# Decoder layer: the second layer norm's normalisation on VectorE in slot 15

### What does this kernel compute?

```python
def _layernorm(x, axis=-1, eps=1e-05):
    m = jnp.mean(x, axis=axis, keepdims=True)
    v = jnp.var(x, axis=axis, keepdims=True)
    return (x - m) / jnp.sqrt(v + eps)
...
    x = _layernorm(x + _L0_attn_ref(x, ...), axis=-1)
    x = _layernorm(x + _L0_xattn_ref(x, ctx_1024, ctx_1024, mask_Bx16xSxS2_ff0, ...), axis=-1)
    x = _layernorm(x + _L0_ffn_ref(x, L0_ffn_w_router, L0_ffn_w_block), axis=-1)
```

### What does the change do?

For the batches but the last, the four normalising operations of the second layer norm leave GpSimd's stream (slot 14) and stand in VectorE's stream in slot 15. The two operations of the reciprocal root stay on GpSimd in slot 14. The function on VectorE is the one that the last batch used, under a new name.

```diff
                     if T is not None and n == at.NORM2_AT:
                         if T.n < B - 1:
                             layer_norm_rstd(T, 2)
-                            normalise(T, 2, "x2")
...
-            def last_normalise(b, n, event):
+            def normalise_here(b, n, event):
                 for a in range(TB):
                     wait(dve, b, f"ln{n}_rstd")
                     v.tensor_scalar(y[:, a, :], y[:, a, :], mv[:, n - 1, a, 0:1], rstd[:, n - 1, a:a + 1],
...
-                    if T is not None and T.n == B - 1 and n == at.NORM2_AT:
-                        last_normalise(T, 2, "x2")
+                    if T is not None and n == (at.NORM2_AT if T.n == B - 1 else at.NORM2_AT + 1):
+                        normalise_here(T, 2, "x2")
...
                     if T is not None and T.n == B - 1 and n == at.NORM3_AT:
-                        last_normalise(T, 3, "out")
+                        normalise_here(T, 3, "out")
```

### What does the profiler show before the change?

How to read it: one execution, slowest core, us unless ns; L and a number is a source line. 1 busy time by engine, 2 the same in 40 slices (tenths; PEclk the granted TensorE clock), 3 DMA queues, 4 the chain that set the end, 5 groups by cost and what they waited for, 6 DMA issues and landing times.

```text
span 1426.2 us, 21413 instructions
## 1 busy us (share of the span) xinstructions
PE 1186.0 (83%) x7586; PEld 499.4 (35%) x7586; DVE 899.1 (63%) x2359; ACT 902.2 (63%) x1023; POOL 436.8 (31%) x506
## 2 busy tenths in 40 slices
PE   5686789888898889978888888988899888889764
PEld 2343333424333343423334243333434233323213
DVE  4637554667566765667566676677656675646655
ACT  5452666685656857667566857578576675656661
POOL 6234113512344222522236122442225222300120
PEclk9797799999999999999999999999999999999896
DMA  5004476474837656475645747376654756688710
GB/s 173 1 1 77 127 170 174 113 205 119 195 108 166 177 131 163 127 174 152 172 115 127 203 124 186 117 151 188 136 161 127 172 138 169 187 197 239 265 58 16
DMA packets 104893, 206.84 MB, mean 145 GB/s; under 512 B 10384, under 2 KB 66320, under 8 KB 104784
## 3 DMA queue, kind: packets, MB, share of 16 engines
q1 hardware_dynamic: 103696, 201.51, 54.3%
q0 software_dynamic: 1088, 3.93, 0.7%
HBM read 184.43 MB, written 20.97 MB: 144 GB/s over the span
## 4 chain that ended last, share of the span: by engine, by line
PE 54%; DVE 22%; ACT 9%; issue 8%; DMA 5%; POOL 2%; SPq 1%; DVEq 0%; ACTq 0%; POOLq 0%
PE psM L1565 18%; PE psO L1723 11%; PE psM L1576 7%; PE psM L1636 6%; PE psS L1702 5%; ACT ex L833 4%; PE psO L1684 4%; PE psS L1669 3%; ACT ex L825 2%; DMA scratch<-stag 2%; DVE mask_t L1007 2%; DMA mask_t<-mask_dram 2%; DVE stag L1111 2%; DVE work L1057 1%; DVE stag L1130 1%
## 5 line engine op out<-in xcount | busy, mean ns | idle before, releaser
L833 ACT ACTIVATE ex<-psS 128x1024 f32<-128x1024 f32 x512 | 507.9, 1025 | 282.8 <-PE psS L1702 281.3
L1723 PE MATMUL psO<-ex,vals 128*17 128x512 f32 x2048 | 280.5, 620 | 19.2 <-issue 8.3
L694 POOL TENSOR_SCALAR_AFFINE_SELECT ex<-ex 128x256 f32<-128x256 f32 (+1 forms) x224 | 112.1, 516 | 506.2 <-ACT ex L825 505.6
L1702 PE MATMUL psS<-q_st,k_st 64*128 64x512 f16 x1024 | 197.4, 397 | 38.8 <-ACT ex L833 36.9
L1007 DVE SCALAR_TENSOR_TENSOR mask_t<-mask_t 128x512 f32<-128x512 f32 x236 | 167.8, 713 | 64.6 <-DMA mask_t<-mask_dram 64.3
L825 ACT ACTIVATE ex<-psS 128x1024 f32<-128x1024 f32 x160 | 162.6, 1022 | 5.7 <-PE psS L1669 5.5
L1702 PEld LDWEIGHTS psS<-q_st,k_st 64*128 64x128 f16 x1024 | 46.3, 93 | 294.6 <-ACT ex L833 152.9
L1130 DVE CAST stag<-psM 128x512 f16<-128x512 f32 x64 | 44.1, 690 | 143.2 <-PE psM L1636 143.2
L1576 PE MATMUL psM<-ident,stag 128*128 128x128 f16 x1024 | 79.0, 229 | 61.1 <-DVE stag L1115 26.6
L1669 PE MATMUL psS<-q_st,k_st 128*128 128x384 f16 (+3 forms) x512 | 99.2, 309 | 23.6 <-ACT ex L825 15.6
L906 ACT ACTIVATE k_st<-psM 128x1024 f16<-128x1024 f16 x64 | 66.0, 1031 | 82.5 <-PE psM L1576 81.7
(11 more groups left out here) (145 smaller groups left out, 1787.6 us busy)
## 6 DMA issues: line engine op xcount, KB each, us to landing
mask_t<-mask_dram SPq DMA_DIRECT2D x236, 512.0 KB, 4.9
scratch<-stag SPq DMA_DIRECT2D x64, 256.0 KB, 3.2
k_st<-scratch SPq DMA_DIRECT2D x128, 128.0 KB, 6.3
q_st<-scratch SPq DMA_DIRECT2D x128, 128.0 KB, 4.0
q_st<-mask_dram SPq DMA_DIRECT2D x10, 512.0 KB, 6.7
k_st<-mask_dram SPq DMA_DIRECT2D x10, 512.0 KB, 6.3
xT<-xT_dram SPq DMA_DIRECT2D x8, 512.0 KB, 7.7
x_tok<-x_dram SPq DMA_DIRECT2D x8, 512.0 KB, 6.0
```

The costliest lines, as they stand in the source:

```text
L694: nc.gpsimd.affine_select(out=view, in_=view, compare_op=ALU.is_ge, fill=0.0, base=0, pattern=[[0, view.shape[1]], [1, P]], channel_multip ...
L833: nc.scalar.activation(ex2(g), pair(b, 2, g)[:, :], ACT.Exp, scale=DH ** -0.5).then_inc(sem["exps2"], 1)
L1702: i = mm(pair(b, 2, n)[:, j * BANK:(j + 1) * BANK], k_st[rows, h, kb * P:(kb + 1) * P], q_st[rows, h, :], start=True, stop=True)
L1723: ins = mm(psO[cross_side(b, q)][32 * stream:32 * stream + VW, :], vals2[:, kb, 2 * q + hh, :], ex2(2 * i + hh)[:, j * BANK:(j + 1) * BANK ...
```

### How fast was the old version?

| | before |
|---|---|
| time, median of 3 runs | 1427.95 us (1425.83 to 1428.91) |
| profiled execution | 1427.81 us |
| its span | 1426.2 us |
| PE busy | 1186.0 us, 83% |
| DVE busy | 899.1 us, 63% |
| ACT busy | 902.2 us, 63% |
| POOL busy | 436.8 us, 31% |
| chain that ended last, by engine | PE 54%, DVE 22%, ACT 9%, issue 8%, DMA 5%, POOL 2% |

### What was expected?

TensorE, with the VectorE work it waits for, was taken to set the pace in slots 14 to 18. A gain of 1 to 1.5 us against 0 to 1 us lost on VectorE gave 1427.0 us, range 1422.5 to 1430.0.

### Faster or slower?

The edit hardly moved the run time (-0.42%).

The changed kernel takes 1421.21 us (median of 13 executions, 1416.39 to 1430.62) against 1427.95 us (13 executions, 1424.46 to 1430.26): ratio 0.9958, 95% interval 0.9942 to 0.9974. It is faster by 0.42%. A second comparison further down gives 0.9973 (0.9961 to 0.9986). The executions of the changed kernel scatter more than those of the kernel before, and the one that was profiled first is its slowest, 1430.62 us with a span of 1429.0 us. So its trace shows what happens inside a turn, but not the gain of the whole.

The account below looks back on a forecast made before the run.

Parts of the forecast that it names:

- x2, the normalised y, would be early and the wait would go: TensorE's transposes of y: x2 there at about 355.4 instead of 359.5, removing at most 3.5 us of waits.
- VectorE's copy of psO, the sums of the value matmul, caps the gain at 0.3 to 0.5 us a turn: Value matmul behind the transposes: moves some 0.3 us, then waits for the copy; about 0.3 to 0.5 us per turn.
- 1 to 1.5 us together: Summed gain over the three turns in which TensorE waited for x2, at about 0.3 to 0.5 us each.
- 0 to 1 us lost: VectorE's net: four operations in slot 15 push the eviction by up to 0.45 us, less some tenths from SBUF sharing.
- The rival with every turn late by 0.6 us: Slot 15: late root in all seven turns pushes VectorE's later work 0.6 us each, 1432 us; slower by over 0.2%: 0.17.
- GpSimd's leaving the SBUF gives back some tenths: VectorE, once GpSimd's normalisation leaves the shared SBUF: should regain some tenths of a us.

Follow-up runs that it names:

- second comparison: The changed kernel run again without edits for a second trace, against 26 executions of the kernel before at 1427.88 us: 1424.09 us, ratio 0.9973.

### Why was the prediction wrong?

The forecast was 1427.0 us, between 1422.5 and 1430.0 us, most likely no change; measured were 1421.21 us, 0.42% faster (interval 0.26% to 0.58%), and in a second comparison 1424.09 us, 0.27% faster.

The main cause of the gain, as far as the traces show it, is that TensorE no longer waits for GpSimd's y at the transposes of slot 18, while GpSimd leaves VectorE alone there. This wins 0.5 us in a turn that has no half clock in slots 14 and 15: from the second residual (VectorE's add ahead of the second layer norm) to the router's transposes 21.49 to 21.50 us before, 20.96 to 20.99 us after. The half microsecond is still there 100 us later, when TensorE resumes behind its 2.62 us wait for VectorE's copy of x1T, the transposed first layer norm of a later batch: 100.09 us behind the residual before and 99.55 to 99.60 us after. With it the stretch of half clock at that wait came out short more often, 3.4 instead of 6.8 us: the long one stood in 3 of 5 such turns before and in none of 7 after. One turn with the long stretch needed 14.67 us from the end of the wait to the projection of the queries, one with the short stretch 13.36 us.

Which of the two it is goes with where the clock falls against TensorE's return. Over nine traces of the two kernels and their variants it was long in the seven turns in which the clock fell 0.52 to 1.04 us ahead of the return, and short in the 38 in which it fell at most 0.47 us ahead of it, or later. In turns without half clock in slots 14 and 15 the fall stayed 98.70 to 100.17 us behind the residual whatever the kernel, and the change brought the return forward.

Point by point:

- **That x2, the normalised y, would be early and the wait would go: right.** TensorE's 3.5 us of waiting for GpSimd's y were gone, and one operation took VectorE 0.408 us, where the forecast took 0.406 us. With the blocks shared out two to each engine, x2 was early too, the same half microsecond was won, and the kernel took 1423.60 us (ratio 0.9964).
- **That VectorE's copy of psO, the sums of the value matmul, caps the gain at 0.3 to 0.5 us a turn: right in the main.** 0.53 us came, of a wait of 1.16 us. The value matmul behind the transposes, which had no wait of its own in that turn, now waits 0.58 us. The profile puts this wait down to the exponentials, which end 0.09 us behind the copy, so the two hold it almost together. The copy itself stood 18.17 us behind the residual before in one of the three turns and 17.82 us in the other two, and stands at 17.79 us now, so in two of them it hardly moved.
- **"1 to 1.5 us together": here the sum failed.** It counted the three turns that waited, up to 0.5 us each, and stopped there. It had no term for what hangs on the moment at which TensorE reaches its next long wait. The trace of before showed that term: TensorE's clock falls to half around the 2.62 us wait for x1T in every steady turn, for 3.4 or 6.8 us, and the longer stretch costs 1.31 us.
- **"0 to 1 us lost" on VectorE: at its lower end.** The four operations took 1.38 us together, and the eviction in slot 16 was pushed by 0.06 us, where up to 0.45 us were forecast. VectorE did wait for the root, six times and 5.5 us in all, but in time in which it had idled anyhow; its idle time ahead of the evictions fell from 143.2 to 128.9 us. The rival with every turn late by 0.6 us did not come.
- **That GpSimd's leaving the SBUF gives back some tenths: right, and more important than forecast.** With the change kept and GpSimd made to do four idle operations of the old size, VectorE's four took 1.61 instead of 1.38 us, a mask scan 0.92 instead of 0.68 us, 21.44 us went by from the residual to the router's transposes, and the kernel took 1425.88 us (ratio 0.9988, 0.9969 to 1.0006). In the kernel before, the same sharing stretched two of GpSimd's four operations, from 1.22 to 1.76 and 1.57 us, in the turns in which x2 was late, and the mask scan to 0.87 to 0.97 us in most of the others. The Trainium skill, SBUF — State Buffer, section "Who interferes with whom", says that a VectorE instruction with two SBUF inputs contends with a GpSimd instruction that reads SBUF, and that "issue order, not op shape, decides who blocks". The traces agree in that the scan, which reads two parts of a mask, and the normalisation stretch each other, now on one engine, now on the other. On the order they are divided: with the idle work the scan, recorded 0.17 us behind the start of GpSimd's operation, was stretched; in the kernel before GpSimd's operation was, though it is recorded 0.06 us ahead of the scan.

An estimate of the sum from the traces: TensorE resumes behind the wait for x1T on average 100.53 us behind the residual before (ten turns) and 100.26 us after (15 turns), which over the five steady turns with this wait is 1.4 us. The long stretch stood in 3 of 10 turns before and in 0 of 15 after, at 1.31 us each, which is 2.0 us over five turns. Together 3.4 us; the medians differ by 6.7 us in the first comparison and by 3.8 us in the second.

What stays open is the rest of the gain and the split of the two parts. The five steady turns as a whole took 831.8 us on average in the two traces of before and 830.4 us in the three of after, which ranged from 826.82 to 834.33 us: a difference of 1.4 us within a wide scatter. Other waits make a part of that scatter. In the slowest of these traces one turn took 166.25 us although its stretch was short, against 164.57 to 165.09 us in the fastest; some 125 us behind the residual VectorE waited 2.14 us for a mask's DMA, and TensorE 1.53 us for the copy of psO behind it. Ahead of the first residual the nine traces took 340.57 to 345.33 us, and behind the sixth 250.96 to 254.63 us, without order by kernel. So the step from the half microsecond to the shorter half clock rests on the turns of nine traces, and not on the times. One copy of 0.27 us on VectorE ahead of the router's scores left 1425.97 us (ratio 0.9987): half of the half microsecond was given back, and one of two turns without half clock in slots 14 and 15 had the long stretch. The same copy behind the wait for x1T kept the short stretch in four of five turns, and yet the kernel took 1425.64 us in the median (1419.57 to 1431.30). Sorted by the mean granted clock of the whole span the changed kernel stays 3 to 5 us ahead at an equal clock, so that mean does not carry the gain.

### What carries over to other kernels?

Where work leaves an engine that shares the SBUF with the one that takes it, look for the taker's idle time at that very place, and count both engines' stretched operations: here 1.4 us on VectorE in idle time replaced some 5 us on GpSimd. A half microsecond won ahead of a long wait of TensorE does not have to stay a half microsecond; read where the granted clock falls at such waits, turn by turn, before the sum is closed. And where executions of one kernel scatter by a per cent, take a second trace before the place of a gain is read from one.

### What did the hardware show that was not expected?

The half clock at one and the same wait of 2.62 us lasted 3.4 us in some turns and 6.8 us in others of the same execution, and cost 1.3 us more in the longer case. The clock fell 1.03 us ahead of TensorE's return in one turn with the long stretch and 0.33 us ahead in one with the short stretch, and the 45 turns looked at part in the same way. The Trainium skill, TensorE: Matmul & The Clock Gate, section "What's actually happening", puts it that "activity releases the throttle"; the granted clock agrees in that it was 0.50 behind the idle time and 1.00 again after some microseconds of busy TensorE.

The mean granted clock of a whole execution was a weak guide: 1423.27 us came with 0.950 in the changed kernel, and so did 1427.97 us on average in the kernel before.
